# DLRM forward pass: all tables gathered, pair products on VectorE, 17 groups of 124 samples

## What was changed

All 26 tables are gathered in every group, so that the one-hot copy of the 26th table and its matmuls go. The samples lie on 124 partitions in 16 groups, and the last 64 samples make a 17th; that is 104 gathers for each of 17 groups. The row numbers of all groups are made at the start, and fetched rows, vectors and turned features have two buffers, used by turns. The products of pairs are made by VectorE: for each pair of tables one multiplication of the two new vectors with all vectors up to them, from SBUF to SBUF, and one reduction over the 64 numbers. TensorE turns the 512 features of a group round in four transposes; the MLPs run for four groups at a time, and their relus move to ScalarE. The loops are written out.

```diff
+LANES = 124
+FEATURES = 512
...
+    groups = -(-samples // LANES)
+    count = [min(LANES, samples - g * LANES) for g in range(groups)]
+    full = samples // LANES
+    spans = [range(b, min(b + 4, groups - 1)) for b in range(0, groups - 1, 4)] + [range(groups - 1, groups)]
+    span_of = {g: b for b, span in enumerate(spans) for g in span}
...
-            def gather(pair_range, end=fetched_tables):
-                for k in pair_range:
-                    for t in range(2 * k, min(2 * k + 2, end)):
...
+            pool.wait_ge(ids_ready, 1)
+            for g in range(groups):
+                if g == 1:
+                    pool.wait_ge(ids_ready, 2 if full == groups else 3)
+                for k in range(pairs):
+                    if g >= 2:
+                        pool.wait_ge(summed, pairs * (g - 2) + k + 1)
+                    for t in range(2 * k, 2 * k + 2):
                         for l in range(lookups):
                             pool.indirect_dma_start(
-                                out=fetched[:, k, t % 2, l, :], out_offset=None, in_=emb_rows,
-                                in_offset=bass.IndirectOffsetOnAxis(ap=row_ids[:, t, l:l + 1], axis=0),
-                            ).then_inc(gathered[k], 16)
...
-            with pool.Fori(1, groups):
-                pool.wait_ge(ids_ready, due_a)
-                pool.reg_add(due_b, due_a, 1)
-                gather(range(0, ids_a))
-                pool.wait_ge(ids_ready, due_b)
-                pool.reg_add(due_a, due_b, 1)
-                gather(range(ids_a, pairs))
+                                out=fetched[0:count[g], g % 2, t, l, :], out_offset=None, in_=emb_rows,
+                                in_offset=bass.IndirectOffsetOnAxis(ap=row_ids[0:count[g], g, t, l:l + 1], axis=0),
+                            ).then_inc(gathered[g % 2][k], 16)
...
-            def make_onehot(n):
-                for k in range(batch):
-                    c = n * batch + k
-                    last = dve.tensor_scalar(onehot[:, n % ring * batch + k, :],
-                                             index_ps[0:chunk_rows, :, :].rearrange("p l b -> p (l b)"),
-                                             row_of[:, c:c + 1], None, ALU.is_equal)
-                last.then_inc(onehot_made, 1)
...
-            def copy_z(begun, sets):
-                for turn in range(turns):
-                    dve.wait_ge(z_done, begun + (turn + 1))
-                    for r in DVE_SAMPLES:
-                        for q in range(4):
-                            last = dve.tensor_copy(z_to(turn, r, q, sets), z_from(turn, r, q, sets))
-                    last.then_inc(z_copied_dve, 1)
...
+            def vectors_of(g, first, end):
+                return vec[0:count[g], g % 2, X_AT + first * dim:X_AT + end * dim].rearrange("p (i d) -> p i d", d=dim)
+
+            def sum_lookups(g, k):
+                dve.wait_ge(gathered[g % 2][k], 16 * 2 * lookups * (g // 2 + 1))
+                dve.tensor_reduce(vectors_of(g, 2 * k + 1, 2 * k + 3),
+                                  fetched[0:count[g], g % 2, 2 * k:2 * k + 2, :, :].rearrange("p t l d -> p t d l"),
+                                  AX.X, ALU.add).then_inc(summed, 1)
+
+            def multiply(g, k):
+                n = 2 * k + 2
+                shape = [count[g], 2, n, dim]
+                if k == 0:
+                    dve.wait_ge(x_ready, g + 1)
+                dve.wait_ge(summed, pairs * g + k + 1)
+                dve.tensor_tensor(products[0:count[g], k % 2, 0:2 * n * dim].rearrange("p (t i d) -> p t i d", t=2, d=dim),
+                                  vectors_of(g, 0, n).unsqueeze(1).to_broadcast(shape),
+                                  vectors_of(g, n - 1, n + 1).unsqueeze(2).to_broadcast(shape),
+                                  ALU.mult).then_inc(multiplied, 1)
+
+            def reduce_products(g, k):
+                n = 2 * k + 2
+                if k == 0 and g >= 2:
+                    dve.wait_ge(transposed, 2 * (g - 1))
+                dve.wait_ge(multiplied, pairs * g + k + 1)
+                dve.tensor_reduce(vec[0:count[g], g % 2, feature_start(k):feature_start(k) + 2 * n],
+                                  products[0:count[g], k % 2, 0:2 * n * dim].rearrange("p (i d) -> p i d", d=dim),
+                                  AX.X, ALU.add).then_inc(zreduced, 1)
+
+            for g in range(groups):
+                for k in range(pairs):
+                    sum_lookups(g, k)
+                    multiply(g, k)
+                    reduce_products(g, k)
...
-            def add_batch(first_chunk, slot, opens, closes):
-                for k in range(batch):
-                    for weights, rows in both:
-                        w = weights[:, bass.ds(first_chunk + k, 1), :].rearrange("p c d -> p (c d)")
-                        last = pe.matmul(rows, w, onehot[:, slot * batch + k, :],
-                                         start=(opens and k == 0), stop=(closes and k == batch - 1))
-                last.then_inc(onehot_used, 1)
-
...
-            def gram(begun, sets):
-                for turn in range(turns):
-                    if turn >= 2:
-                        pe.wait_ge(z_copied_act, begun + (turn - 1))
-                        pe.wait_ge(z_copied_dve, begun + (turn - 1))
-                    columns = slice(4 * sets[0], 4 * sets[-1] + 4)
-                    for n in range(fours):
-                        b = 4 * (turn * fours + n)
-                        four = vec[0:dim, b:b + 4, :]
-                        last = pe.matmul(z_ps[turn % 2][:, n, :].rearrange("p (b j) -> p b j", b=4)[:, :, columns],
-                                         four.rearrange("p b i -> p (b i)"), four[:, :, columns],
-                                         start=True, stop=True)
-                    last.then_inc(z_done, 1)
...
+            def transposes(g):
+                if g > 0:
+                    pe.wait_ge(turned_made, 2 * g)
+                pe.wait_ge(zreduced, pairs * g + pairs - 2)
+                for c in range(1, chunks):
+                    last = pe.transpose(turn_ps[:, c, 0:count[g]], vec[0:count[g], g % 2, c * P:(c + 1) * P],
+                                        identity[0:count[g], 0:count[g]])
+                last.then_inc(transposed, 1)
+                pe.wait_ge(x_ready, min(g + 2, groups))
+                pe.wait_ge(zreduced, pairs * g + pairs)
+                pe.transpose(late_ps[:, dim:dim + count[g]], vec[0:count[g], g % 2, 0:P],
+                             identity[0:count[g], 0:count[g]]).then_inc(transposed, 1)
...
+            for g in range(groups):
+                transposes(g)
+                if g + 2 < groups:
+                    make_x(g + 2)
+                if g == spans[span_of[g]][-1]:
+                    top(span_of[g])
```

More of the change, by code:

```diff
@@ L13, with feature_start, dlrm_kernel @@
 P = 128
[L14 to L33, removed]
+LANES = 124
+FEATURES = 512
+X_AT = 448
+ONE_AT = 447
+def feature_start(pair):
+    if pair == 12:
+        return 0
+    if pair == 11:
+        return 52
+    return 128 + sum(4 * (k + 1) for k in range(pair + 1, 11))
+def dlrm_kernel(nc, dense, sparse_idx, emb, bw0, bb0, bw1, bb1, bw2, bb2, tw0, tw1, tb1, tw2, tb2, out):
+    dense_in, samples = dense.shape
+    _, tables, lookups = sparse_idx.shape
@@ L34, in dlrm_kernel @@
     rows_per_table = emb.shape[1]
     dim = emb.shape[2]
-    assert lanes == P and groups * lanes == samples
     vectors = tables + 1
-    assert 2 * dim == P and vectors <= Q
+    pairs = tables // 2
+    assert pairs == 13 and tables == 2 * pairs and 2 * dim == P
+    assert X_AT + dim == FEATURES and feature_start(0) + 4 <= ONE_AT
     h1, h2 = bw0.shape[1], bw1.shape[2]
-    t1, t2 = tw0x.shape[1], tw1.shape[2]
+    t1, t2 = tw0.shape[2], tw1.shape[2]
     kb1, kb2, kt1, kt2 = h1 // P, h2 // P, t1 // P, t2 // P
@@ L42, in dlrm_kernel @@
     assert kb1 == kt1 == 4 and kb2 == kt2 == 2
[L43 to L57, removed]
@@ L68, in dlrm_kernel, with columns, width @@
+    span_of = {g: b for b, span in enumerate(spans) for g in span}
+    def columns(span):
+        return slice(span[0] * LANES, span[0] * LANES + sum(count[g] for g in span))
+    def width(span):
+        return sum(count[g] for g in span)
+    widest = max(width(span) for span in spans)
+    per_sample = tables * lookups
     emb_rows = emb.rearrange("t r d -> (t r) d")
-    kept_rows = emb[kept].rearrange("(p c) d -> p c d", c=chunks)
-    idx_by_lane = sparse_idx.rearrange("(p g) t l -> p (g t l)", g=groups)
@@ L81, in sem @@
             return ctx.enter_context(nc.semaphore(name))
-        raw_idx = sb("raw_idx", [P, groups * per_group], I32)
-        row_ids = sb("row_ids", [P, tables, lookups], I32)
+        raw_idx = sb("raw_idx", [P, groups, per_sample], I32)
+        row_ids = sb("row_ids", [P, groups, tables, lookups], I32)
         base_int = sb("base_int", [P, tables, lookups], I32)
```

(282 more changed lines are left out.)

195 lines of the change are left out of this document (12 added, 183 removed).

## The computation

```python
for W, b in bot:                       # 13 -> 512 -> 256 -> 64
    x = relu(x @ W.T + b)              # x: 2048 samples x 64
# 26 tables of 12500 rows x 64; 4 lookups of each table for a sample, added up
E = vmap(lambda tab, ix: tab[ix].sum(axis=1))(emb_tables, sparse_idx)
Tcat = concatenate([x, E])             # 27 vectors of 64 for each sample
Z = einsum('bim,bjm->bij', Tcat, Tcat)
R = concatenate([x, Z[lower triangle, 351 products]])
for W, b in top:                       # 415 -> 512 -> 256 -> 1
    R = R @ W.T + b                    # relu, sigmoid after the last
```

## Baseline

| what | value |
|---|---|
| median of 3 runs | 2048.4 us (2048.15 to 2050.54) |
| span of the profiled execution | 3460.0 us |
| GpSimd (POOL) busy in it | 1524.1 us, 44% |
| VectorE (DVE) busy | 1521.3 us, 44% |
| TensorE (PE) busy | 1859.0 us, 54% |
| ScalarE (ACT) busy | 360.4 us, 10% |
| gathers of 128 rows | 1604 |

### Its profile

One profiled execution on the slowest core, in us unless ns is written; L12 is line 12 of the kernel. 1 busy time (PEld: TensorE's weight loads), 2 busy tenths in 40 slices (PEclk: granted clock), 3 DMA queues, 4 the chain that ended last, 5 costly groups with the idle time before them and its releaser, 6 DMA issues.

```text
span 3460.0 us, 20138 instructions
## 1 busy us (share of the span) xinstructions
PE 1859.0 (54%) x6326; PEld 909.1 (26%) x6326; DVE 1521.3 (44%) x3043; ACT 360.4 (10%) x1242; POOL 1524.1 (44%) x1614
## 2 busy tenths in 40 slices
PE   1544737537465373654746548455484553844537
PEld 0113213132141321313313123131231312413127
DVE  2533527336263362633715337154372542724424
ACT  1001001010010100101001010010100101001013
POOL 7564451544515435164351642526425264252640
PEclk7665757657576575665856658567585675855756
DMA  4110010100101001010010100101001010010100
GB/s 106 19 22 15 15 20 5 20 16 14 20 3 21 17 13 20 5 21 17 11 20 6 21 17 10 21 7 21 17 9 20 8 21 17 8 20 9 21 18 1
DMA packets 53387, 60.23 MB, mean 17 GB/s; under 512 B 26467, under 2 KB 26595, under 8 KB 53222
## 3 DMA queue, kind: packets, MB, share of 16 engines
q0 software_dynamic: 51328, 52.66, 8.1%
q1 hardware_dynamic: 1470, 6.56, 0.6%
q10 hardware_dynamic: 566, 0.73, 0.1%
HBM read 59.83 MB, written 0.01 MB: 17 GB/s over the span
## 4 chain that ended last, share of the span: by engine, by line
issue 35%; PE 29%; another core or an unknown queue 20%; DVE 13%; ACT 1%; DMA 0%; DVEq 0%; SPq 0%
PE low_ps L520 9%; PE high_mid_ps L520 8%; DVE onehot L341 6%; PE first_ps L567 4%; DVE z L401 4%; PE z_ps L552 3%; DVE sums L353 2%; PE rest_ps L496 1%; PE pair_ps L536 1%; PE first_ps L564 1%; PE first_ps L488 1%; ACT vec L282 1%; PE index_ps L508 0%; ACT z L292 0%
## 5 line engine op out<-in xcount | busy, mean ns | idle before, releaser
L228 POOL DMA_INDIRECT fetched<-in_emb,row_ids x1604 | 1522.3, 949 | 1833.0 <-DVE row_ids L327 1353.7
L341 DVE TENSOR_SCALAR onehot<-index_ps,row_of 125x512 bf16<-125x512 f32 x1500 | 1006.6, 742 | 921.8 <-remote 507.9
L520 PE MATMUL high_mid_ps<-onehot,high_mid 125*128 125x512 bf16 x1500 | 664.1, 443 | 349.3 <-issue 347.0
L520 PE MATMUL low_ps<-onehot,low 125*64 125x512 bf16 x1500 | 681.5, 454 | 306.1 <-issue 302.8
L552 PE MATMUL z_ps<-vec 64*128 64x112 f32 (+2 forms) x1088 | 260.0, 423 | 662.3 <-issue 266.5
L401 DVE COPY z<-z_ps 32x28 f32<-32x28 f32 (+2 forms) x1088 | 222.1, 204 | 872.5 <-remote 562.0
L552 PEld LDWEIGHTS z_ps<-vec 64*128 64x128 f32 x1088 | 237.1, 321 | 700.4 <-ACT z L292 404.2
L520 PEld LDWEIGHTS low_ps<-onehot,low 125*64 125x64 bf16 x1500 | 167.1, 111 | 756.1 <-issue 756.1
L520 PEld LDWEIGHTS high_mid_ps<-onehot,high_mid 125*128 125x128 bf16 x1500 | 147.4, 98 | 749.0 <-issue 747.4
L292 ACT ACTIVATE z<-z_ps 32x28 f32<-32x28 f32 (+2 forms) x1088 | 223.9, 206 | 733.6 <-remote 562.1
L279 ACT ACTIVATE vec<-pair_ps 64x512 f32<-64x512 f32 x64 | 55.5, 866 | 2050.6 <-PE pair_ps L536 1072.7
(11 more groups left out here) (44 smaller groups left out, 315.7 us busy)
## 6 DMA issues: line engine op xcount, KB each, us to landing
fetched<-in_emb,row_ids POOLq DMA_INDIRECT x1604
raw_piece<-in_emb SPq DMA_DIRECT2D x4, 781.2 KB
tw0z_sb<-in_tw0z SPq DMA_DIRECT2D x1, 1792.0 KB
raw_idx<-in_sparse_idx SPq DMA_DIRECT2D x1, 780.0 KB, 5.9
bw_sb<-in_bw ACTq DMA_DIRECT2D x1, 512.0 KB
tw_sb<-in_tw SPq DMA_DIRECT2D x1, 512.0 KB
tw0x_sb<-in_tw0x SPq DMA_DIRECT2D x1, 128.0 KB
dense_sb<-in_dense ACTq DMA_DIRECT2D x1, 104.0 KB
```

Of the source, the lines that this page charges most:

```text
L228: pool.indirect_dma_start(out=fetched[:, k, t % 2, l, :], out_offset=None, in_=emb_rows, in_offset=bass.IndirectOffsetOnAxis(ap=row_ids[:, ...
L341: last = dve.tensor_scalar(onehot[:, n % ring * batch + k, :], index_ps[0:chunk_rows, :, :].rearrange("p l b -> p (l b)"), row_of[:, c:c + ...
L520: last = pe.matmul(rows, w, onehot[:, slot * batch + k, :], start=(opens and k == 0), stop=(closes and k == batch - 1))
```

## On the chip

The edit cost 51.1% of the run time.

The changed kernel takes 3095.45 us (median of 3 runs, 3095.28 to 3096.51) against 2048.4 us: 1.511 times as long, 95% interval 1.509 to 1.514. The forecast was 1860 us.

What follows compares the result with a forecast made beforehand. The prediction took the issue of gathers on GpSimd to bound the kernel. It summed 1664 x 0.87 = 1448, short group 80, products 300, start and tail 30 to 1858 us; predicted 1860 us, range 1560 to 2440.

Steps and rivals of the forecast that it cites:

- The kernel is bound by the issue of the gathers, before and after: GpSimd, kernel before: 1604 gathers of 0.95 us plus 0.30 us of issue take 2002 us, nearly all of 2048.4 us.
- VectorE's products read two operands from SBUF, hold up the gathers and cost some 300 us: VectorE's pair products, about 26 us a group: a gather that starts under one ends only after it; some 300 us in all.
- the forecast share of 0.6 to 0.7: Part of the VectorE products' time, about 26 us a group, that was claimed to stretch gathers; some 300 us in all.
- VectorE's own work is not the limit: VectorE's products, sums and reductions were claimed to need 66 to 86 us a group and not to limit the kernel.
- The price of a gather lies between 0.54 us, if it goes by lists, and 1.21 us, if it goes by rows; take 0.87 us: GpSimd's gathers of 124 rows, 4 lists of 31: at the middle price, 1664 x 0.87 = 1448 us.
- both bounds: Price of a 124-row gather, from the 0.94 us at 128 rows: 0.54 us by lists, 1.21 us by rows.
- The prediction's own reading, of 32 packets for 128 rows as 16 lists and 16 completions: Gather queue: the 32 packets of a 128-row gather were read as 16 lists of 8 rows and 16 completions.
- the likeliest case: The middle price of 0.87 us for a 124-row gather, behind the 1860 us predicted; faster was given 0.58.
- The 104 gathers of 64 rows, forecast at 80 us: GpSimd's gathers for the short last group of 64 samples, claimed to take 80 us together.
- The strongest way to a slower kernel, price by rows, gives 2425 us: Rival on GpSimd's gathers: 1664 x 1.21 us plus the same other terms is 2425 us; slower was given 0.39.
- Number of gathers: GpSimd after the change: 1664 gathers of 124 rows and 104 of 64, against 1604 before.

## Looking back

### Why the prediction was wrong: a gather of 124 rows got dearer, not cheaper

The main cause is the size of a gather. With 124 rows GpSimd is busy for 1.29 us with one, with 128 rows for 0.94 us; 0.30 us of issue come on top of either. Only putting the 128 lanes back, with everything else of the change kept, took the time from 3095.45 to 2450.8 us, which is 645 of the 1047 us lost. The rows give the same within 1%: 1664 gathers dearer by 0.345 us are 574 us, the 104 gathers of the 17th group 126 us, and from that come off 60 us, since the longer gathers hide more of VectorE's products (these stretch gathers by 286 us here, and by 346 us at 128 lanes): 640 us.

Point by point:

- *The kernel is bound by the issue of the gathers, before and after.* Right, for the kernel before by the sum of its gathers (2002 of 2048.4 us), for the new one by its trace. After the change GpSimd and its issue are 99% of the chain that ended last, and VectorE waits 1913 us for rows.
- *VectorE's products read two operands from SBUF, hold up the gathers and cost some 300 us.* Right, and for the reason given. A multiplication with both operands in SBUF keeps a gather that starts under it from being written until it is over; 221 of them, 447 us together, stretched the gathers by 286 us. With a constant in PSUM as the second operand, the same 446 us of multiplications stretched nothing and the kernel took 2810.3 us. At 128 lanes, where less of a product is hidden behind the gather that already runs, they cost 343 us. So the size was met in part by luck: the forecast share of 0.6 to 0.7 of the multiplications' time holds beside gathers of 1.29 us (286 of 447 us, 0.64), but beside shorter ones, as the prediction supposed them, it was larger (346 of 421 us, 0.82, beside gathers of 0.94 us).
- *VectorE's own work is not the limit.* Right: 36% busy.
- *The price of a gather lies between 0.54 us, if it goes by lists, and 1.21 us, if it goes by rows; take 0.87 us.* This is the step that failed. (Lists are the equal shares into which the rows of a gather divide.) With its 0.30 us of issue a gather of 124 rows takes 1.59 us, outside both bounds. So 1664 of them cost 2651 us and not 1448 us. The prediction saw that 124 rows divide into 4 lists of 31, not into 16 of 8, and let the price go by the rows or by the number of lists. What the price follows is the length of a list, with as many lists as the largest divisor of the rows up to 16: in a run with 18 sizes, 4 to 127 rows in a list, it rose with that length from 0.90 to 2.55 us. From 8 rows in a list (0.94 us) to 127 that is about 13.5 ns a row, while 126 rows in 14 lists of 9 cost 0.97 us. That GpSimd writes such lists is how the prices are read here; no view shows the lists themselves. The prediction's own reading, of 32 packets for 128 rows as 16 lists and 16 completions, would give 20 packets for 124 rows, and they made 48. Both bounds came from dividing the 0.94 us of one shape; a single shape couldn't say which way the price moves, and the likeliest case was put into the middle of two guesses. The 104 gathers of 64 rows, forecast at 80 us, took 126 us for the same reason: with half the rows in the same 16 lists a gather fell only from 0.944 to 0.905 us.
- *The strongest way to a slower kernel, price by rows, gives 2425 us.* The direction was right and the size too low by 670 us, nearly all of it the same term: 1664 gathers at 1.593 us and not 1.21 us are 637 us more.
- *Number of gathers.* 1664 and 104, as forecast. With 128 lanes and without the held-up gathers the changed design takes 2107.4 us, 58 us above the kernel before: fetching the 26th table too costs 60 gathers, or 75 us at 1.25 us. Beside its gathers the new kernel has 29 us of start and tail; what the 46 us of the kernel before were (2048.4 - 2002), its stretched profile can't tell. The work that the change takes off TensorE, ScalarE and VectorE gave back at most the 17 us between these 75 and 58 us, since it was not on the path.

So the 1047 us, in the order in which the runs take them apart, are 58 us for the rest of the change, the gathers of the 26th table above all, 343 us for products from two SBUF operands, and 645 us for 124 lanes in 17 groups.

### What to carry to other kernels

Where gathers issued by GpSimd set the time, choose the number of rows so that it divides evenly into 16 lists, or nearly (112, 120, 126 and 128 rows all took under 1 us): four rows less cost over a quarter more for every gather here, 1.59 us and not 1.25 us with its issue. Then look at what VectorE does meanwhile. A long operation with both operands in SBUF held the next gather until it ended, and one operand in PSUM took the whole hold-up away. That operand was a constant here; what it costs to bring a real factor into PSUM was not measured. And when a price is known for one shape only, let the range include prices on the far side of it, or measure the shape, before a sum of 1664 of them is built on it.

### What was not expected of the hardware

A gather's price hardly depends on how many rows it fetches, and strongly on how they divide: 127 rows took 2.55 us, 126 rows 0.97 us. And the profiled execution of the kernel before lasted 3460.0 us against 2048.4 us timed, while that of the new kernel lasted 3093.6 us against 3095.45 us, though the new one moves more packets; what stretched the former was not tried.
